# A mixture-of-experts stage whose gathered rows are turned by a DMA in every second tile

## The chip, the cores and the metric

The kernel runs on one core of a Trainium2 chip. The metric is the time of one execution on the device in microseconds; each figure is the median of several runs. The engines are TensorE (PE), VectorE (DVE), ScalarE (ACT), GpSimd (POOL) and SyncE (SP), which here only issues DMAs.

## The reference

```python
xn = _layernorm(x)                       # x: 4 x 512 tokens x 512
# attention: 32 heads, 8 key/value heads, head size 128, causal softmax, times w_o
# feed-forward, 8 experts, the top 2 of each token:
logits = xn @ W_gate + b_gate
_, top_idx = top_k(logits, 2)
y_all = relu(einsum('bsd,edh->bseh', xn, W_e) + b_e)
y = take_along_axis(y_all, top_idx[..., None], axis=2).mean(axis=2)
out = x + attention(xn) + y
```

All tensors are float32. The kernel gets near float32 precision from f16 matmuls: each value is split in a high and a low f16 part, and a product is made of three matmuls (high x high, high x low, low x high).

## The kernel before

It runs in three stages. The first normalises x, turns it, makes keys and values, and picks the experts. The second, the expert stage, works through NS = 39 tiles of 128 gathered token rows, sorted by expert. The third is the attention with the output projection, 32 iterations of four row blocks (i = 0 to 3), about 1,100 of 1,435 us.

A tile i of the expert stage goes through this chain:

1. GpSimd issues an indirect DMA (L531) that gathers 128 rows of 1024 f16 (high and low half of 512 values) from `xrows` in HBM into `xg`, a ring of three.
2. `slot_rows(i)`: TensorE turns the eight blocks of 128 x 128 (L1313) into a PSUM bank. In the profile the banks are called `outb` and `att`. Its end raises `xg_filled`, which also frees the slot of `xg` for the gather of tile i + 3.
3. `copy_xg(i)`: ScalarE copies the bank to `xgT` (L663), a ring of three, and raises `xgT_done`.
4. `expert_product(i)`: twelve matmuls of 512 columns (L1224, into the `sco` banks) raise `y_filled`.
5. VectorE scales and adds the bias (L1071, `y_out`), ScalarE applies the relu (`relu(i)`, L701, `relu_done`), SP stores the 256 KB of `y` to `yrows` in HBM (L414).

Each engine has its order written out. TensorE does product i, then `slot_rows(i + 2)`. ScalarE does `copy_xg(i + 2)`, then `relu(i)`. SP, whose DMAs all go through one hardware queue (q1 on the page), issues just ahead of the stage the first load of w_q (L389) and four loads of keys and values (L397, L401), 256 KB each; then the 39 stores, and behind the store of tile 15 a load of w_o (L393, 1 MB). After product 4 and in a few other places TensorE also does a tiny transpose and matmul for the scale of a weight (L1232), which wait for VectorE.

In the attention stage SP issues for each row block a transposing DMA (L426) from SBUF to SBUF; for i = 0 it is 128 x 1024 f16, for i = 1, 2 and 3 two, three and four times as wide. In its first part GpSimd gathers the rows of `yrows` (L548, L556, 256 KB each) and adds them to the result. In the profile, tensors of the two large SBUF areas are called `high_half` (with `xg`, `xgT`, `y`) and `low_half`.

Of the kernel before, what the change touches and what calls it, by code (L numbers as in the profile page):

```python
# [24 lines left out]
def attention_moe(nc, x, w_q, w_k, w_v, w_o, w_gate, b_gate, w_e, b_e, out):  # L25
# [12 lines left out]
    NS = (TOP * T + NE * (P - 1)) // P  # L38
    RING = 3
# [38 lines left out]
    def for_q(g):  # L78
        return 5 + 2 * g

    def for_o(g):
        return 6 + 2 * g
# [5 lines left out]
    with ctx:  # L88
# [6 lines left out]
        def sem(name):  # L95
            return ctx.enter_context(nc.semaphore(name))
# [41 lines left out]
        def hi_part(at, n, dt=F16):  # L138
            return high_half[:, at:at + n].bitcast(dt) if dt != F16 else high_half[:, at:at + n]
# [19 lines left out]
        xgT = hi_part(16384, 3072).rearrange("p (r s k c) -> p r s k c", r=RING, s=2, k=KT)  # L159
        xg = hi_part(20480, 3072).rearrange("p (r n) -> p r n", r=RING)  # L160
# [98 lines left out]
        we_hi, we_ready = sem("we_hi"), sem("we_ready")  # L259
        xg_loaded = [sem(f"xg_loaded{i}") for i in range(RING)]  # L260
        xg_filled, xgT_done = sem("xg_filled"), sem("xgT_done")
        y_filled, y_out, relu_done = sem("y_filled"), sem("y_out"), sem("relu_done")
        y_stored = [sem(f"y_stored{i}") for i in range(RING)]
        yg_loaded = [sem(f"yg_loaded{i}") for i in range(RING)]
# [35 lines left out]
        def tile_at(first, b):  # L300
            return {2 * QT * (b - 1) + first + i: b * QT + i for i in range(QT)}

        HI_AT, LOW_AT, TURN_AT, COPY_AT, ROW_AT = ({f: t for b in range(1, B) for f, t in tile_at(first, b).items()}
                                                  for first in (3, 4, 5, 6, 5))

        def q_turn(n):

            return n + 7 if 0 <= n + 7 < STEPS else None
# [19 lines left out]
        def _(sp):  # L328
# [63 lines left out]
            def load_group_o(g):  # L392
                sp.dma_start(stage_w.rearrange("p (r n) -> p r n", r=R),  # L393
                             wo_v[:, g * R:(g + 1) * R, :]).then_inc(group_loaded, 16)
# [5 lines left out]
            def load_v(it):  # L400
                sp.dma_start(vs[it % 2].rearrange("p t s d -> p t (s d)"),  # L401
                             vrows[it // B, it % B]).then_inc(v_loaded[it % 2], 16)
# [6 lines left out]
            for it in range(2):  # L409
                load_k(it)  # L410
                load_v(it)
            for i in range(NS):
                sp.wait_ge(relu_done, i + 1)
                sp.dma_start(yrows[i * P:(i + 1) * P, :], y[:, i % RING, :]).then_inc(y_stored[i % RING], 16)  # L414
                if i == 15:
                    sp.wait_ge(wq_ready, R)
                    load_group_o(0)
# [38 lines left out]
        def _(pool):  # L456
# [69 lines left out]
            for i in range(4):  # L526
                pool.wait_ge(xrow_stored[i], 16 * NT // 4)
            for i in range(NS):
                if i >= RING:
                    pool.wait_ge(xg_filled, i - RING + 1)  # L530
                pool.indirect_dma_start(out=xg[:, i % RING, :], out_offset=None, in_=xrows,  # L531
                                        in_offset=bass.IndirectOffsetOnAxis(ap=source[:, i:i + 1], axis=0)
                                        ).then_inc(xg_loaded[i % RING], 16)
# [62 lines left out]
        def _(act):  # L596
# [58 lines left out]
                               scale=cscale[:, WE[e]:WE[e] + 1]).then_inc(we_hi, 1)  # L655

            def copy_xg(i):
                act.wait_ge(xg_filled, i + 1)
                if i == 0:
                    act.wait_ge(we_ready, NE - 1)  # L660
                if i >= RING:
                    act.wait_ge(y_filled, i - RING + 1)
                act.activation(xgT[:, i % RING], xbank[i % RING].rearrange("p (s k c) -> p s k c", s=2, k=KT),  # L663
                               ACT.Copy).then_inc(xgT_done, 1)
# [34 lines left out]
            def relu(i):  # L699
                act.wait_ge(y_out, i + 1)  # L700
                act.activation(y[:, i % RING, :], y[:, i % RING, :], ACT.Relu, scale=0.5).then_inc(relu_done, 1)  # L701

            def group_q_hi(g, r):
                act.wait_ge(a_scaled, for_q(g) + 1)
                if g == 0:
                    act.wait_ge(kv_filled, FILLS_KV)
                if g >= 2:
                    act.wait_ge(q_filled, GROUP * (g - 1))
                src = stage_w.rearrange("p (k c) -> p k c", k=KT)[:, :, r * HEAD:(r + 1) * HEAD]
                act.activation(wq[g % 2][:, r, HI], src, ACT.Copy, scale=cscale[:, WQ[g]:WQ[g] + 1]).then_inc(wq_hi, 1)  # L710

            def group_o_hi(g, r):
                act.wait_ge(a_scaled, for_o(g) + 1)
                if g == 0:
                    act.wait_ge(kv_filled, FILLS_KV)
                if g >= 2:
                    act.wait_ge(out_filled, GROUP * (g - 1))
                src = stage_w.rearrange("p (r n) -> p r n", r=R)[:, r, :]
                act.activation(wo[g % 2][:, r, HI, :], src, ACT.Copy,
                               scale=cscale[:, WO[g]:WO[g] + 1]).then_inc(wo_hi, 1)  # L720

            for i in range(NS):
                if i + 2 < NS:
                    copy_xg(i + 2)
                relu(i)
                if i in (10, 11, 12, 13):
                    group_q_hi(0, i - 10)
                if i in (26, 27, 28, 29):
                    group_o_hi(0, i - 26)
# [489 lines left out]
        def _(pe):  # L1219
            def products(dst, pairs):  # L1220
                n = len(pairs)
                for i, (stat, mov) in enumerate(pairs):
                    for m, (a, b) in enumerate(PARTS):
                        ins = pe.matmul(dst, stat(a), mov(b), start=(i == 0 and m == 0),  # L1224
                                        stop=(i == n - 1 and m == len(PARTS) - 1))
                return ins

            def spread_turn(b, bank):

                n = BATCH[b][1]  # L1230
                pe.wait_ge(a_masked, b + 1)
                pe.transpose(turn_at(bank, n), abf[:, 0:n], identb[:, :]).then_inc(a_turned, 1)  # L1232

            def spread_all(b, bank):

                n = BATCH[b][1]
                pe.wait_ge(a_diag, b + 1)
                pe.matmul(spread_at(bank, n), onesb[:, :], diag[:, 0:n], start=True, stop=True).then_inc(a_spread, 1)
# [66 lines left out]
            def slot_rows(i):  # L1305
                pe.wait_ge(xg_loaded[i % RING], 16 * (i // RING + 1))
                if i == 0:
                    pe.wait_ge(routed, 1)
                    pe.wait_ge(source_ready, 1)
                if i >= RING:  # L1310
                    pe.wait_ge(xgT_done, i - RING + 1)
                for c in range(2 * KT):
                    ins = pe.transpose(xbank[i % RING][:, c * P:(c + 1) * P], xg[:, i % RING, c * P:(c + 1) * P],  # L1313
                                       ident[:, :])
                ins.then_inc(xg_filled, 1)
# [8 lines left out]
            for f in range(FILLS_KV):  # L1324
# [30 lines left out]
                if f in (58, 60):  # L1355
                    slot_rows((f - 58) // 2)

            def expert_product(i):
                e = pe.value_load(expi[0:1, i:i + 1], min_val=0, max_val=NE - 1)
                k = i % RING  # L1360
                if i == 0:
                    pe.wait_ge(we_ready, NE)
                if i < RING:
                    pe.wait_ge(kv_ready, FILLS_KV - KVB + i + 1)
                if i >= RING:
                    pe.wait_ge(y_out, i - RING + 1)
                pe.wait_ge(xgT_done, i + 1)
                products(ybank[k][:, :],
                         [(lambda a, c=c: xgT[:, k, a, c, :],
                           lambda b, c=c: we[:, bass.ds(e, 1), b, c * D:(c + 1) * D]) for c in range(KT)]  # L1370
                         ).then_inc(y_filled, 1)

            for i in range(NS):
                expert_product(i)
                if i + 2 < NS:
                    slot_rows(i + 2)
                if i == 4:
                    spread_turn(for_q(0), few)
                if i == 7:
                    spread_all(for_q(0), few)  # L1380
                if i == 20:
                    spread_turn(for_o(0), few)
                if i == 23:
                    spread_all(for_o(0), few)
# [108 lines left out]
```

## Time and profile before

| | |
|---|---|
| median of 3 runs | 1432.66 us (1432.15 to 1433.87) |
| the profiled execution | 1437.35 us, span 1435.1 us |
| TensorE / VectorE / ScalarE / GpSimd busy | 1371.9 / 966.6 / 862.8 / 333.9 us |
| mean granted TensorE clock | 0.992 |
| expert stage in the trace | product 0 starts at 216.8 us, product 38 ends about 336 us |
| HBM read, written | 71.06 MB, 35.39 MB |

The span reaches from the first to the last instruction; the profiled execution's own time is 2.3 us longer. Shares of busy time are means over stages with different limits. An issue of SP is listed with the time that it held SP; when the data landed is a number of its own, counted from the start of the issue.

### The profile page before, as it was taken

The page shows a single profiled execution, that of the slowest core. Times are in us where ns is not written, and L with a number is a line of the kernel's source. Part 1 is how long each engine was busy: PE and PEld are TensorE (multiplying, and loading weights), DVE is VectorE, ACT ScalarE, POOL GpSimd, SP SyncE. Part 2 cuts the span into 40 slices and gives each one's busy share as a digit, 9 for nine tenths or more (in the row PEclk, how much of TensorE's full clock was granted, in tenths as well). Part 3 has the DMA queues.
Part 4 walks back from the last instruction along what each step waited for, and adds up shares of the span by engine and source line. Part 5 has one row for each costly group of instructions (what it writes and reads, how often), then busy time and mean ns, then how long its engine had stood idle before and what let it go on. Part 6 is the DMA issues. An engine that isn't in the chain of part 4 may idle for free.

```text
span 1435.1 us, 22100 instructions
## 1 busy us (share of the span) xinstructions
PE 1371.9 (96%) x7463; PEld 666.9 (46%) x7463; DVE 966.6 (67%) x2688; ACT 862.8 (60%) x2063; POOL 333.9 (23%) x301
## 2 busy tenths in 40 slices
PE   4999799999997999999999999999999999999987
PEld 2554345554443444444444444444444444444443
DVE  6678543333877697677777777777667777777674
ACT  4562344554765666666767666666666676666662
POOL 1155512335146443030303031120303030303000
PEclk9999899999999999999999999999999999999999
DMA  5885246653749785645465565645464546555546
GB/s 199 276 281 169 73 140 207 204 173 114 155 91 175 124 161 89 137 91 117 89 130 104 113 133 103 132 89 118 89 140 89 118 94 132 101 112 111 106 81 184
DMA packets 396095, 191.79 MB, mean 134 GB/s; under 512 B 337168, under 2 KB 353552, under 8 KB 395856
## 3 DMA queue, kind: packets, MB, share of 16 engines
q1 hardware_dynamic: 390304, 171.76, 53.1%
q0 software_dynamic: 5680, 18.62, 5.0%
q8 instruction: 62, 1.02, 0.3%
q14 instruction: 49, 0.40, 0.1%
HBM read 71.06 MB, written 35.39 MB: 74 GB/s over the span
## 4 chain that ended last, share of the span: by engine, by line
PE 72%; DVE 11%; DMA 3%; ACT 1%; issue 1%; POOL 1%; SPq 0%; DVEq 0%
PE outb L1224 22%; PE gen L1224 18%; PE sco L1224 18%; PE att L1224 12%; DVE high_half L1141 4%; DMA low_half<-low_half 2%; DVE acc L1172 1%; DVE low_half L1181 1%; DVE low_half L1159 1%; DVE low_half L1154 1%; PE sco L1253 1%; DVE negmax L1147 1%; PE att L1313 1%; POOL high_half L521 1%; ACT high_half L738 1%
## 5 line engine op out<-in xcount | busy, mean ns | idle before, releaser
L738 ACT ACTIVATE high_half<-high_half,negmax,score_scale 128x32 f32<-128x32 f32 (+15 forms) x512 | 307.9, 602 | 237.5 <-DVE negmax L1147 235.3
L1141 DVE CUSTOM_DVE_ANT_0 high_half<-sco,causal 128x32 f32<-128x32 f32 (+15 forms) x512 | 197.8, 438 | 272.2 <-PE sco L1224 272.1
L1224 PE MATMUL gen<-xt,high_half 128*128 128x512 f16 x1632 | 375.5, 380 | 0.0
L1224 PE MATMUL outb<-high_half,low_half 128*128 128x512 f16 x1536 | 352.5, 379 | 16.9 <-DVE acc L1172 16.7
L491 POOL TENSOR_SCALAR high_half<-high_half,cscale 128x512 f32<-128x512 f32 x64 | 100.7, 1574 | 704.4 <-ACT high_half L710 360.9
L766 ACT ACTIVATE low_half<-high_half,rinv 128x32 f16<-128x32 f32 (+15 forms) x512 | 224.1, 510 | 56.1 <-DVE rinv L1189 56.1
L1181 DVE SCALAR_TENSOR_TENSOR low_half<-high_half,rinv,low_half 128x32 f16<-128x32 f32 (+15 forms) x512 | 253.2, 555 | 1.9 <-ACT low_half L766 1.9
L1224 PEld LDWEIGHTS outb<-high_half,low_half 128*128 128x128 f16 x1536 | 147.5, 98 | 207.7 <-issue 23.3
L1224 PE MATMUL att<-low_half,high_half 128*128 128x512 f16 x960 | 230.7, 382 | 10.6 <-DMA low_half<-low_half 10.6
L1224 PEld LDWEIGHTS gen<-xt,high_half 128*128 128x128 f16 x1632 | 158.5, 98 | 174.9 <-issue 1.9
L1224 PE MATMUL sco<-high_half,low_half 128*128 128x32 f16 (+15 forms) x1536 | 200.3, 279 | 3.1 <-DVE rowmax L1141 3.1
L1224 PEld LDWEIGHTS sco<-high_half,low_half 128*128 128x128 f16 x1536 | 121.3, 98 | 76.5 <-DVE rowmax L1141 9.3
L1224 PEld LDWEIGHTS att<-low_half,high_half 128*128 128x128 f16 x960 | 94.0, 98 | 126.0 <-DMA low_half<-low_half 12.1
L752 ACT ACTIVATE low_half<-att 128x512 f16<-128x512 f32 x128 | 75.6, 590 | 77.2 <-PE att L1224 77.1
L1224 PE MATMUL sco<-low_half,high_half 128*128 x468 | 107.2, 379 | 0.7 <-issue 0.7
L1172 DVE SCALAR_TENSOR_TENSOR acc<-outb,out_scale,acc 128x512 f32<-128x512 f32 x128 | 94.8, 741 | 8.4 <-PE outb L1224 8.4
L738 ACT ACTIVATION_READ_ACCUMULATOR high_half<-high_half,negmax,score_scale 128x1 f32 x512 | 95.5, 186 | 0.0
L1154 DVE TENSOR_TENSOR low_half<-gen,low_half 128x512 f16<-128x512 f32 x128 | 87.4, 683 | 7.9 <-ACT low_half L747 7.9
L1159 DVE TENSOR_TENSOR low_half<-att,low_half 128x512 f16<-128x512 f32 x128 | 87.1, 680 | 6.5 <-ACT low_half L752 6.5
L1071 DVE SCALAR_TENSOR_TENSOR high_half<-sco,cundo,high_half 128x512 f32<-128x512 f32 x39 | 29.3, 751 | 76.7 <-PE sco L1224 72.0
L640 ACT ACTIVATE high_half<-sco 128x512 f16<-128x512 f32 x48 | 28.6, 596 | 87.0 <-PE sco L1224 45.5
L747 ACT ACTIVATE low_half<-gen 128x512 f16<-128x512 f32 x128 | 73.5, 575 | 9.6 <-PE gen L1224 9.6
(144 smaller groups left out, 1093.7 us busy)
## 6 DMA issues: line engine op xcount, KB each, us to landing
yrows<-high_half SPq DMA_DIRECT2D x39, 256.0 KB, 2.8
vrows<-high_half SPq DMA_DIRECT2D x32, 256.0 KB, 3.1
krows<-high_half SPq DMA_DIRECT2D x32, 256.0 KB, 2.4
high_half<-in_L_attn_w_q_dram SPq DMA_DIRECT2D x8, 1024.0 KB, 5.8
high_half<-krows SPq DMA_DIRECT2D x32, 256.0 KB, 3.2
high_half<-vrows SPq DMA_DIRECT2D x32, 256.0 KB, 3.5
high_half<-in_L_attn_w_o_dram SPq DMA_DIRECT2D x8, 1024.0 KB, 6.5
low_half<-in_L_ffn_W_e_dram SPq DMA_DIRECT2D x6, 1024.0 KB, 8.1
```

The costliest lines, as they stand in the source:

```text
L491: pool.tensor_scalar(src, src, cscale[:, col:col + 1], None, ALU.mult).then_inc(pool_chain, 1)
L738: last = act.activation(row, row, ACT.Exp, bias=negmax[:, i, c:c + 1], scale=score_scale[:, (it // B) % 2:(it // B) % 2 + 1], accum_out=ro ...
L747: act.activation(qT[:, it % 2, HI, :, r, :], gen[qi % 2][:, :].rearrange("p (c q) -> p c q", q=CH), ACT.Copy).then_inc(q_hi, 1)
L752: act.activation(oT[:, m % QT, HI].rearrange("p r (c q) -> p c r q", c=CT), att[m % 2][:, :].rearrange("p (c r q) -> p c r q", c=CT, r=R), ...
L766: last = act.activation(ps_split[i][:, HI, c, 0:w], pr[i][:, at:at + w], ACT.Copy, scale=rinv[:, i, c:c + 1])
L1071: dve.scalar_tensor_tensor(out=y[:, i % RING, :], in0=ybank[i % RING][:, :], scalar=cundo[:, bass.ds(e + WE[0], 1)], in1=be[:, bass.ds(e, ...
L1141: ins = dve.tensor_tensor_reduce(pr[i][:, a:a + w], sco[SCORE_BANK[f % FILLS_IT]][:, at:at + w], causal[:, S - w:S], 1.0, LOWEST, ALU.add, ...
L1154: dve.tensor_tensor(qT[:, it % 2, LO, :, r, :], gen[qi % 2][:, :].rearrange("p (c q) -> p c q", q=CH), qT[:, it % 2, HI, :, r, :], ALU.sub ...
L1159: dve.tensor_tensor(oT[:, m % QT, LO].rearrange("p r (c q) -> p c r q", c=CT), att[m % 2][:, :].rearrange("p (c r q) -> p c r q", c=CT, r= ...
L1172: dve.scalar_tensor_tensor(out=a, in0=outb[:, :], scalar=out_scale[:, g % 2:g % 2 + 1], in1=a, op0=ALU.mult, op1=ALU.add).then_inc(out_add ...
L1181: ins = dve.scalar_tensor_tensor(out=ps_split[i][:, LO, c, 0:w], in0=pr[i][:, at:at + w], scalar=rinv[:, i, c:c + 1], in1=ps_split[i][:, H ...
L1224: ins = pe.matmul(dst, stat(a), mov(b), start=(i == 0 and m == 0), stop=(i == n - 1 and m == len(PARTS) - 1))
```

## The change

Tiles n = 3, 5, 7, ..., 37 (`by_dma(n)`) are no longer turned by TensorE and copied by ScalarE. SP issues a transposing DMA from `xg` straight to `xgT` instead. It stands in SP's order at the top of iteration i = n - 2, ahead of the store of tile n - 2; it waits for the gather of n and for product n - 3, the last reader of that slot of `xgT`. The product of such a tile waits for the DMA (`xgT_turned`), and so does the gather that takes the slot of `xg` next. The other tiles stay as they were, with their counts adapted.

```diff
+        xgT_turned = [sem(f"xgT_turned{i}") for i in range(RING)]
+        def by_dma(i):
+
+            return i > 2 and i % 2 == 1
+
+        def turned_before(i):
+            return sum(not by_dma(j) for j in range(i))
+
+        def dma_turned_before(i):
+            return sum(by_dma(j) for j in range(i % RING, i, RING))
...
             for i in range(NS):
+                n = i + 2
+                if n < NS and by_dma(n):
+                    sp.wait_ge(xg_loaded[n % RING], 16 * (n // RING + 1))
+                    sp.wait_ge(y_filled, n - RING + 1)
+                    sp.dma_start(xgT[:, n % RING].rearrange("p s k c -> p (s k) c"), xg[:, n % RING],
+                                 transpose=True).then_inc(xgT_turned[n % RING], 16)
                 sp.wait_ge(relu_done, i + 1)
                 sp.dma_start(yrows[i * P:(i + 1) * P, :], y[:, i % RING, :]).then_inc(y_stored[i % RING], 16)
...
             for i in range(NS):
-                if i >= RING:
-                    pool.wait_ge(xg_filled, i - RING + 1)
+                if i >= RING and by_dma(i - RING):
+                    pool.wait_ge(xgT_turned[i % RING], 16 * dma_turned_before(i))
+                elif i >= RING:
+                    pool.wait_ge(xg_filled, turned_before(i - RING + 1))
...
             def copy_xg(i):
-                act.wait_ge(xg_filled, i + 1)
+                act.wait_ge(xg_filled, turned_before(i + 1))
...
-                if i + 2 < NS:
+                if i + 2 < NS and not by_dma(i + 2):
                     copy_xg(i + 2)
...
                 if i >= RING:
-                    pe.wait_ge(xgT_done, i - RING + 1)
+                    pe.wait_ge(xgT_done, turned_before(i - RING + 1))
...
-                pe.wait_ge(xgT_done, i + 1)
+                if by_dma(i):
+                    pe.wait_ge(xgT_turned[k], 16 * dma_turned_before(i + RING))
+                else:
+                    pe.wait_ge(xgT_done, turned_before(i + 1))
...
                 expert_product(i)
-                if i + 2 < NS:
+                if i + 2 < NS and not by_dma(i + 2):
                     slot_rows(i + 2)
```

## Rows read from the trace of the kernel before

**Rows 1.** The page: engines' busy time, then the chain that ended last.
```profile
PE 1371.9 (96%) x7463; PEld 666.9 (46%) x7463; DVE 966.6 (67%) x2688; ACT 862.8 (60%) x2063; POOL 333.9 (23%) x301
...
PE 72%; DVE 11%; DMA 3%; ACT 1%; issue 1%; POOL 1%; SPq 0%; DVEq 0%
```

**Rows 2.** Busy time by stretch; last the granted clock, DMA share, GB/s.
```profile
600.00:732.00 132.00, 131.11 (x694) 63.24 (x693) 96.49 (x293) 88.27 (x232) 21.77 (x16) 1.00 0.55 111
280.00:336.00 56.00, 56.00 (x362) 29.58 (x361) 18.33 (x33) 30.27 (x41) 13.76 (x15) 1.00 0.49 157
422.00:436.00 14.00, 13.48 (x75) 6.35 (x73) 12.79 (x21) 7.75 (x18) 12.18 (x12) 1.00 0.70 148
441.00:465.00 24.00, 15.39 (x81) 7.43 (x79) 17.85 (x43) 9.41 (x28) 13.49 (x12) 0.89 1.19 178
```

**Rows 3.** Order of time, steady expert stage: start, us, instruction, [idle before <-releaser].
```profile
300.74 2.75 PE L1224 MATMUL sco<-low_half,high_half 128*128 x12
...
303.33 0.61 PE L1313 MATMUL att<-ident,high_half 128*128 128x128 f16 x8
...
303.78 2.75 PE L1224 MATMUL sco<-low_half,high_half 128*128 x12
303.98 1.02 ACT L663 ACTIVATE high_half<-att 128x1024 f16<-128x1024 f16 x1 [0.89 <-PE att L1313]
...
305.55 0.32 SPq L414 DMA_DIRECT2D yrows<-high_half  x1
...
331.11 5.34 PE L1224 MATMUL sco<-low_half,high_half 128*128 x24
```

**Rows 4.** DMA issues, attention stage, 600 to 732 us; last column median us to landing.
```profile
low_half<-low_half SPq DMA_TRANSPOSE x16, 4.3
```

**Rows 5.** DMA issues of 596.5 to 597.5 us (i = 0), no gathers near.
```profile
high_half<-krows SPq DMA_DIRECT2D x1, 256.0 KB, 3.1
low_half<-low_half SPq DMA_TRANSPOSE x1, 3.5
```

**Rows 6.** DMA issues of 359 to 360 us (i = 0), beside gathers.
```profile
low_half<-low_half SPq DMA_TRANSPOSE x1, 4.2
```

**Rows 7.** DMA issues of 640 to 641 us (i = 1, twice as wide), no gathers.
```profile
low_half<-low_half SPq DMA_TRANSPOSE x1, 4.3
```

**Rows 8.** DMA issues of 425 to 427 us (i = 1), beside gathers.
```profile
low_half<-low_half SPq DMA_TRANSPOSE x1, 6.9
```

**Rows 9.** DMA issues of 422 to 441 us: the gathers of GpSimd.
```profile
high_half<-yrows,slotu POOLq DMA_INDIRECT x7, 5.8
```

**Rows 10.** DMA issues of the expert stage, 280 to 336 us: the gathers.
```profile
high_half<-xrows,high_half POOLq DMA_INDIRECT x15, 3.5
```

**Rows 11.** DMA issues of 457 to 457.5 us (i = 0).
```profile
low_half<-low_half SPq DMA_TRANSPOSE x1, 12.8
```

**Rows 12.** Order of time, SP's queue, where the expert stage begins.
```profile
222.71 0.53 SPq L401 DMA_DIRECT2D high_half<-vrows  x1
223.28 1.64 SPq L414 DMA_DIRECT2D yrows<-high_half  x2
```

**Rows 13.** DMA issues of 223 to 224 us: the store of tile 0.
```profile
yrows<-high_half SPq DMA_DIRECT2D x1, 256.0 KB, 8.0
```

**Rows 14.** Order of time, TensorE: products 3 and 5.
```profile
225.87 2.75 PE L1224 MATMUL sco<-low_half,high_half 128*128 x12
...
233.57 2.76 PE L1224 MATMUL sco<-low_half,high_half 128*128 x12 [0.65 <-issue]
```

**Rows 15.** Order of time, TensorE in the attention stage, around two waits.
```profile
359.57 0.66 PE L1224 MATMUL sco<-high_half,low_half 128*128 128x384 f16 x3 [2.23 <-DVE rowmax L1141]
360.07 4.44 PE L1224 MATMUL gen<-xt,high_half 128*128 128x512 f16 x12
...
464.42 5.30 PE L1224 MATMUL att<-low_half,high_half 128*128 128x512 f16 x12 [8.01 <-DMA low_half<-low_half]
```

**Rows 16.** DMA issues of 271 to 273 us: the store of tile 16.
```profile
yrows<-high_half SPq DMA_DIRECT2D x1, 256.0 KB, 6.3
```

## The prediction

> **What bounds the kernel now.** I read the page first, then a table by stage, then the order of time in the expert stage. TensorE is busy for 96% of the span and carries 72% of the chain that ended last, with the attention stage's matmuls at its head [rows 1]. So time saved on TensorE counts if nothing else steps in front, and the later attention stage (131.1 of 132 us busy) passes an earlier or a later start on to the end [rows 2]. In the expert stage TensorE is busy in all of 56 us at a granted clock of 1.00 [rows 2]. The order of time shows why: one tile's twelve matmuls start at 300.74, eight transposes at 303.33, the next tile's matmuls at 303.78 [rows 3]. A tile takes 3.04 us and no engine makes TensorE wait. VectorE, ScalarE and GpSimd wait for TensorE instead.
>
> **What is removed.** Of the 39 tiles, n = 3, 5, ..., 37 lose their eight transposes: 18 tiles. Two expert products back to back, with no transposes between, take 5.34 us from the first start to the last end, one alone 2.75 [rows 3], so a product is 2.59 us and the transposes of a tile cost 3.04 - 2.59 = 0.445 us. All of it lies on the path: 18 x 0.445 = **8.0 us** saved. The 18 ScalarE copies of 1.02 us go as well; ScalarE sits idle 0.89 us for TensorE ahead of such a copy [rows 3], so they cover nothing and are worth nothing. They do bring the relu of the tile two before a turned one forward by a microsecond, which nothing waits for.
>
> **What is added: a deadline on SP's queue.** The transposing DMA of tile n is issued on SP at the top of iteration n-2, behind the y store of tile n-3, which waits for that tile's relu. Counted from the start of product n-3 (300.74): ScalarE's copy of tile n-1 starts at 303.98, behind it on ScalarE comes the relu, and the y store is issued at 305.55, 4.81 later, taking 0.32 [rows 3]. With the 0.04 us between two issues of SP (222.71 + 0.53 to 223.28 [rows 12]) the transpose is issued 4.81 + 0.32 + 0.04 = 5.2 us after product n-3 starts. TensorE wants it after three products and two sets of transposes, 3 x 2.59 + 2 x 0.445 = 8.65. The cover is 3.45 us, about 3.4 after a 0.1 us wake-up. If the landing takes L, tile n is late by s = L - 3.4. Product n-3 is an even tile and follows turned tile n-4, so lateness repeats from n-4 to n and not from n-2 to n: a late tile n also delays TensorE's arrival at n+2, whose transpose had been issued on time. The price is s once in two turned tiles, at most 9 times.
>
> **What L is.** The same shape, 128 x 1024 f16, is what the attention stage turns for i = 0. One such DMA issued right behind a 256 KB load landed in 3.5 us [rows 5]; one beside gathers landed in 4.2 [rows 6]. A DMA of twice that width took 4.3 alone [rows 7] and 6.9 beside gathers [rows 8], 1.6 times as long, which would make 5.6 of the 3.5. So the bounds are 3.5 and 5.6. The share of the DMA engines speaks for the middle: a tile's gather and store, 512 KB, use 0.49 x 3.04 = 1.5 us of all sixteen; 132 us of the attention stage hold 16 transposing DMAs [rows 2, 4], four iterations of 33 us, each with 1 + 2 + 3 + 4 units of 1024 columns and 1 MB of loads (k, v and its part of the weights): 0.55 x 33 = 18.2 us less 3.0 for the loads is 1.5 us a unit. Two tiles and one transpose then need 2 x 1.5 + 1.5 = 4.5 of 5.6 us, a share of 0.80; at 0.70 gathers landed in 5.8 instead of the 3.5 of today's expert stage [rows 2, 9, 10]. I take L = 4.4, nearer the row of this very shape, so s = 1.0.
>
> A transpose uses twice the DMA time of plain bytes: 1.5 us for 256 KB against 0.75 [rows 2]. The Trainium skill (Advanced Engine Details and Errata, "X-Bar Transpose (TRN2)") says that on this chip transposing DMAs are as fast as regular ones; in landing time the trace nearly agrees (3.5 against 3.1 for a load of as many bytes [rows 5]), in engine share it doesn't. By the rule the steady term of the sum would be 0; by the rows it is 7.
>
> **Where the queue is full at the start.** Up to 223.24 SP issues the 1 MB load of w_q and four 256 KB loads, and the y store of tile 0, at 223.28 behind these [rows 12], lands only after 8.0 us, at 231.3 [rows 13]. The transpose of tile 3 is the next thing on this queue (about 223.9). If it is served in order it can't land before 231.3; I add 1.3 us, one transpose's DMA share less the gathers of tiles 6 and 7, which now wait for it. TensorE, which today starts product 3 at 225.87 [rows 14], would start it at 232.7. An idle time of 8.0 us was followed by matmuls at about half speed, twelve in 5.30 us instead of 2.75, and one of 2.23 us by twelve in 4.44 [rows 15]: 2.6 and 1.7 us lost. Product 5 would then start at 232.7 + (2.59 + 2.6) + 2.59 + 0.44 + 0.3 for the spread = 241.2 against 233.57 today [rows 14], which is already 1.6 later than 225.87 and two tiles of 3.04, a gap that the new wait would cover. **+7.7 us**, in which the transposes saved at tiles 3 and 5 are counted. If the transpose were served beside the loads it would land at 223.9 + 3.5 = 227.4, and product 5 start at 233.4: -0.2.
>
> **The second burst.** Product 16 starts 11 tiles of 3.04 after 233.57 [rows 14], at 267.0, so its y store is issued at 271.8; with the 1 MB load of w_o ahead of it, it takes 6.3 us, to 278.1 [rows 16]. The transpose of tile 19 is right behind it. I let it land at 278.9; product 19 is due at 267.0 + 8.65 = 275.7: 3.3 us late with the wake-up, and 1.7 at the lower clock. **+4.9 us**, or nothing if it isn't served in order.
>
> **What else is moved.** GpSimd's gather of tile m waits, where m-3 is turned, for the DMA instead of for TensorE. TensorE wants that gather two products after product m-3 starts, 5.2 us; it lands in 3.5, up to 5.8 under load [rows 9, 10]. I cost it at 0 with the upper end 0.6 a pair; GpSimd's queue has nothing else in it, but the gather of the odd tile behind it follows 1.3 us later and has 7.8 us, since its transpose is not issued sooner. The y stores queue behind the transposes on SP; their banks have three tiles' time, 0.
>
> **The sum.** 16 x -0.445 = -7.1; +7.7; +4.9; steady, on the 7 pairs that the two bursts leave, 7 x 1.0 = +7.0. Together +12.5 us. The profiled execution took 1437.35 (span 1435.1), so the changed one's profile should show about 1450; the median of the runs, 1432.66, becomes **1445**.
>
> **Rivals.**
> - *Hidden after all (other side).* The transposes are served beside the loads and land in 3.5 us: s = 0.1. -7.1 - 0.2 + 0.7 = -6.6, 1426. For it: TensorE is all that binds the stage, and 3.5 was measured behind a load. Against: the y store that took 8.0 us. It decides where L stays under 3.4 and the first one lands before 227.4; with only the steady part hidden the sum is still +6.2, 1439.
> - *It cancels.* The bursts cost about 4 instead of 12.6 (first landing near 229, no half clock) and s stays near 0.4: -7.1 + 4 + 3, within 0.2% of 1432.66, which is about what a measurement here tells from no change.
> - *The DMA engines become the bound.* L = 5.6: s = 2.2, and idle of this length has cost 1.7 more at half clock [rows 15]: 7 x 3.9 = 27.3 in place of 7.0, +33, 1466. For it: from 441 to 465 the share passed 1 with one load, gathers and transposes together, gathers took 5.8 already at 0.70 [rows 9], and one transpose of this shape landed in 12.8 us there [rows 2, 11]. At 12.8 in every pair it would be 7 x 9.4 = 66, near 1504. Against: such a landing was seen only where the share was over 1. I give landings over 10 us 0.01 of the 0.20. The Trainium skill (VectorE: DVE Perf Modes, "The three transpose paths") gives 1309 ns for a 128 x 128 block through the DMA; eight one by one would be 10.5 us and the time near 1488, an estimate; the 3.5 us of eight blocks [rows 5] contradict it.
>
> **How the numbers follow.** Forecast 0.57 (its own range 1437 to 1456: steady term 0.7 to 14, bursts 1 us either way), DMA bound 0.20, hidden 0.13, cancels 0.10. Range 1430 to 1466: it leaves out about half of the hidden case and half of the DMA-bound one, 0.17. Faster by over 0.2%: 0.14 (hidden and a little of the cancelling case); within 0.2%: 0.09; slower: 0.77.
>
> **What would show it.** In the changed trace: product 3 starting near 232.7 behind a long wait for the DMA, followed by matmuls at half clock; a wait of 3 us at product 19; waits of about 1 us before every second turned product, each released by a DMA into the xgT tile; landing of these transposes at a median near 4.4; products back to back at 2.59 us where transposes are gone. I am wrong if product 3 starts before 228, if no wait of TensorE names the DMA after tile 21, or if the wait is for a gather; and if the stalls of the attention stage near 357 and 457 us change their size, which the sum takes as fixed.

## The result, and the profile after

The changed kernel is slower: 1453.41 us median (1450.88 to 1457.77, 4 runs) against 1433.26 for the kernel before (4 runs). The ratio is 1.0142, 95% interval [1.0112, 1.0171], so +20 us where +12.5 was forecast. The profiled execution took 1457.77 us, span 1456.0. All times compared in this document are of undisturbed executions; a single disturbed one (1612.21 us, in run 11) is left out of its ratio.

The page first, with the rows that answer to [rows 1]:

```profile
PE 1373.1 (94%) x7319; PEld 661.5 (45%) x7319; DVE 965.2 (66%) x2688; ACT 846.4 (58%) x2045; POOL 335.2 (23%) x301
...
PE 69%; DVE 11%; DMA 5%; ACT 2%; issue 1%; POOL 1%; SPq 0%; DVEq 0%
```

There are 144 matmul instructions fewer (18 x 8), and TensorE is busy for as long all the same (1371.9 us before): 7.2 us of half clock, below, nearly make up for the 8.0 us of transposes that are gone. The DMA's share of the chain rose from 3 to 5%. Who made TensorE wait in the expert stage (216 to 360 us; us in total, times, longest); before, no wait of TensorE in this stage named a DMA:

```profile
PE sco L1243 <- DMA high_half<-high_half: 20.9, 12, 6.1
PE att L1332 <- DMA high_half<-xrows,high_half: 1.3, 1, 1.3
PE sco L1243 <- DVE high_half L1090: 0.7, 1, 0.7
```

TensorE in order of time: the start of the stage, the stretch of the second burst and the longest waits behind it. The one row of GpSimd (POOL) is the gather that takes the place of tile 17. L1243 are the products (x24: two tiles), L1332 the transposes that are left; these rows answer to [rows 3, 14]:

```profile
224.68 0.61 PE L1332 MATMUL att<-ident,high_half 128*128 128x128 f16 x8
231.35 8.28 PE L1243 MATMUL sco<-low_half,high_half 128*128 x24 [6.05 <-DMA high_half<-high_half]
...
240.15 5.35 PE L1243 MATMUL sco<-low_half,high_half 128*128 x24
...
253.34 5.35 PE L1243 MATMUL sco<-low_half,high_half 128*128 x24 [1.21 <-DMA high_half<-high_half]
258.53 0.61 PE L1332 MATMUL outb<-ident,high_half 128*128 128x128 f16 x8
259.44 5.35 PE L1243 MATMUL sco<-low_half,high_half 128*128 x24 [0.31 <-DMA high_half<-high_half]
...
279.46 5.35 PE L1243 MATMUL sco<-low_half,high_half 128*128 x24 [0.67 <-DVE high_half L1090]
279.48 0.95 POOL L550 DMA_INDIRECT high_half<-xrows,high_half  x1 [4.01 <-DMA high_half<-high_half]
...
286.10 0.62 PE L1332 MATMUL att<-ident,high_half 128*128 128x128 f16 x8 [1.29 <-DMA high_half<-xrows,high_half]
...
289.47 8.22 PE L1243 MATMUL sco<-low_half,high_half 128*128 x24 [2.75 <-DMA high_half<-high_half]
...
325.15 5.35 PE L1243 MATMUL sco<-low_half,high_half 128*128 x24 [1.55 <-DMA high_half<-high_half]
...
346.99 6.79 PE L1243 MATMUL sco<-low_half,high_half 128*128 x24 [3.80 <-DMA high_half<-high_half]
```

Two products take 5.35 us after a wait of 1.21, but 8.28, 8.22 and 6.79 after waits of 6.05, 2.75 and 3.80: 7.2 us of half clock together. The wait of 0.67 at tile 17 (279.46) is put down to VectorE, whose instruction was the last to end before it. But the product needs VectorE's work on tile 14 only, done at 272.7. Its transposing DMA, issued at 274.21, landed after 5.0 us, and the gather that waits for the same DMA starts at 279.48: tile 17 waited for its DMA like the others. The first turned tile (231.35) waits for a DMA issued at 223.37, right behind the store of tile 0, issued at 222.83, that itself landed late. The DMA issues of 223 to 224 us, then those of 338 to 339 us (last column us to landing), then all transposes of the stage (x18, median):

```profile
yrows<-high_half SPq DMA_DIRECT2D x1, 256.0 KB, 7.3
high_half<-high_half SPq DMA_TRANSPOSE x1, 7.7
...
high_half<-xrows,high_half POOLq DMA_INDIRECT x2, 7.9
high_half<-high_half SPq DMA_TRANSPOSE x1, 8.2
...
high_half<-high_half SPq DMA_TRANSPOSE x18, 5.1
```

The median landing is 5.1 us, and now and then one takes 8, a gather beside it too, with no load near (338.6). The stretch of [rows 2], 280 to 336 us:

```profile
280.00:336.00 56.00, 48.25 (x250) 22.80 (x249) 17.53 (x30) 18.64 (x27) 15.10 (x16) 0.94 0.77 198
```

TensorE is busy in 48 of 56 us, at a clock of 0.94, and the DMA share went from 0.49 to 0.77.

Where the time went, by stage: from the first product to the first query matmul it was 216.76 to 336.29, 119.5 us, and is 216.47 to 359.24, 142.8 us: +23.2. What lies behind the stage took 1098.8 and takes 1096.8. The stage adds up from the starts: -8.0 for the transposes; +6.2 at tile 3 and 2.9 of half clock behind it; +8.1 from tile 17 to 19 (0.8 for tile 17's DMA, 1.5 for a gather, 2.9 for tile 19's DMA, 2.9 of half clock); +15.3 at the other turned tiles (13.9 in delays of 0.2 to 4.0 us, 1.4 of half clock); less 2.0 for small gaps of before; and 0.7 that I did not place.

### The profile page after: what moved, and what is told of

It reads as the page before. It is cut to its first block, busy times and chain, and to the rows that moved or that the text cites. A ratio compares the mean times of both kernels' runs of the same rounds, so it can differ in the third digit from the quotient of the medians.

```text
span 1456.0 us, 21794 instructions
## 1 busy us (share of the span) xinstructions
PE 1373.1 (94%) x7319; PEld 661.5 (45%) x7319; DVE 965.2 (66%) x2688; ACT 846.4 (58%) x2045; POOL 335.2 (23%) x301
## 4 chain that ended last, share of the span: by engine, by line
PE 69%; DVE 11%; DMA 5%; ACT 2%; issue 1%; POOL 1%; SPq 0%; DVEq 0%
PE outb L1243 22%; PE gen L1243 17%; PE sco L1243 16%; PE att L1243 12%; DVE high_half L1160 4%; DMA high_half<-high_half 3%; DMA low_half<-low_half 2%; DVE acc L1191 1%; DVE low_half L1200 1%; DVE low_half L1178 1%; DVE low_half L1173 1%; PE sco L1272 1%; DVE negmax L1166 1%; ACT high_half L757 1%; POOL high_half L538 1%
## 5 line engine op out<-in xcount | busy, mean ns | idle before, releaser
L1243 PE MATMUL gen<-xt,high_half 128*128 128x512 f16 x1632 | 373.8, 379 | 0.0
L1243 PE MATMUL outb<-high_half,low_half 128*128 128x512 f16 x1536 | 354.2, 380 | 16.1 <-DVE acc L1191 15.9
L1200 DVE SCALAR_TENSOR_TENSOR low_half<-high_half,rinv,low_half 128x32 f16<-128x32 f32 (+15 forms) x512 | 253.1, 555 | 1.9 <-ACT low_half L785 1.9
L1243 PEld LDWEIGHTS outb<-high_half,low_half 128*128 128x128 f16 x1536 | 147.9, 98 | 208.2 <-issue 26.1
L1243 PE MATMUL att<-low_half,high_half 128*128 128x512 f16 x960 | 230.7, 382 | 8.0 <-DMA low_half<-low_half 8.0
L1243 PEld LDWEIGHTS gen<-xt,high_half 128*128 128x128 f16 x1632 | 158.1, 98 | 173.8
L1243 PE MATMUL sco<-high_half,low_half 128*128 128x32 f16 (+15 forms) x1536 | 200.5, 279 | 4.3 <-DVE rowmax L1160 4.3
L1243 PEld LDWEIGHTS sco<-high_half,low_half 128*128 128x128 f16 x1536 | 121.2, 97 | 77.8 <-DVE rowmax L1160 10.9
L1243 PEld LDWEIGHTS att<-low_half,high_half 128*128 128x128 f16 x960 | 94.1, 98 | 123.2 <-DMA low_half<-low_half 9.5
L1243 PE MATMUL sco<-low_half,high_half 128*128 x468 | 111.7, 398 | 21.6 <-DMA high_half<-high_half 20.9
L1243 PEld LDWEIGHTS sco<-low_half,high_half 128*128 128x128 f16 x468 | 47.1, 102 | 79.0 <-issue 33.3
```

The lines of the kernel that those rows point to most:

```text
L1200: ins = dve.scalar_tensor_tensor(out=ps_split[i][:, LO, c, 0:w], in0=pr[i][:, at:at + w], scalar=rinv[:, i, c:c + 1], in1=ps_split[i][:, H ...
```

## Experiments

Each ran beside the kernel before, on one of two chips where that had medians of 1435.2 to 1436.3 us; so ratios are compared. The changed kernel was not run there again, so its 1.0142 comes from its own comparison. The first five tell apart the cover, the bursts, the traffic and the number of transposes.

**1. The DMA of tile n one iteration sooner**, ahead of the store of tile n-3:

```diff
-                n = i + 2
+                n = i + 3
```

> SP issues the transposing DMA of tile n one iteration sooner, ahead of the store of tile n-3 and not behind it; all else as in the changed kernel. Theory (deadline): the stalls come from a landing of about 5 us against a cover of 3.4. Issued right after product n-3 ends, 2.9 us after its start, the cover is 5.7, so the repeated waits (about 14 us and 1.5 of half speed) go but for the tiles behind the bursts of loads: 1436 to 1441. Rival (DMA engines as the bound): an earlier issue moves no bytes away, landings grow by what the issue gained, and it stays at 1449 or above.

1442.41 us against 1436.25, ratio 1.0035 [1.0019, 1.0051] where the change has 1.0142: some 15 us of the 20 are gone by moving one issue 2.4 us forward (2.8 us behind the start of product n-3 in place of 5.2). TensorE's waits for the DMA (third column longest), and the landing of the 18 transposes:

```profile
PE sco L1243 <- DMA high_half<-high_half: 13.2, 4, 4.9
...
high_half<-high_half SPq DMA_TRANSPOSE x18, 3.9
```

Four waits are left of twelve: tile 3 (4.80), 11 (1.27), 19 (4.91, behind the load of w_o) and 29 (2.19). The repeated ones went; what stays is the landings of 6.9 to 10.7 us. The time missed the forecast by 1.4 us. The run doesn't separate the cover from the landing, as the median landing fell too, from 5.1 to 3.9 us. Run 10 does that: its median of 4.7 us is above the old cover of 3.4, and its waits are gone. The place in the queue ahead of the store doesn't explain the 3.9 by itself: with the same early issue the medians were 4.4 in run 6 and 5.0 in run 8.

**2. Tiles 3, 5, 7 and 19 back to TensorE:**

```diff
-            return i > 2 and i % 2 == 1
+            return i > 8 and i % 2 == 1 and i != 19
```

> Tiles 3, 5, 7 and 19 go back to TensorE, the other 14 stay with the DMA. Theory (served in order behind the loads): the 6.2 us wait at tile 3 with its 2.9 of half speed and the 8 at 17 to 19 go, 1.8 us of transposes come back, and the repeated waits of the rest stay: 1438 to 1443. Rival (any first transpose in the queue waits, or the stall only moves to the next turned tile): above 1448.

1448.60 us (1438.59 to 1459.84), ratio 1.0080 [1.0056, 1.0104]. The waits at 3 and 19 are gone and the ratio fell by 0.6%, about 9 us, but the time lies just inside the rival's range (above 1448), not in the theory's. In the profile (its slowest run, 1459.84) TensorE still waits nine times for the DMA, 4.67 us at tile 11 and 5.11 at tile 33, for landings of 8.7 and 9.2 us with no load among the DMAs of that time:

```profile
257.77 7.96 PE L1243 MATMUL sco<-low_half,high_half 128*128 x24 [4.67 <-DMA high_half<-high_half]
...
339.02 8.29 PE L1243 MATMUL sco<-low_half,high_half 128*128 x24 [5.11 <-DMA high_half<-high_half]
```

The 3.4 us of cover lose against these wherever they fall, so leaving out the bursts gains less than the bursts' own rows say. How much of this the median execution (1448.60) has, its profile doesn't show.

**3. The kernel before with 18 unused transposes of the same rows**, into a free part of SBUF:

```diff
+                    sp.dma_start(scratch, xg[:, n % RING], transpose=True).then_inc(turned[n % RING], 16)
...
                 if i >= RING:
                     pool.wait_ge(xg_filled, i - RING + 1)
+                if i >= RING and by_dma(i - RING):
+                    pool.wait_ge(turned[i % RING], 16 * dma_turned_before(i))
```

Left out of this excerpt, here and in run 4: as all 18 write the same place, SP also waits for each of these DMAs before it issues the next, and VectorE waits for all of them before the attention stage's first mask.

> The kernel before, with the same 18 transposing DMAs issued at the same places into an unused part of SBUF; TensorE and ScalarE turn every tile as before and no product waits for the DMA, only the gather that reuses the slot does. Theory (the wait for the landing is the cost, the traffic is not): 1433 to 1438, the excess from the gather of tile 6 that waits for the DMA of tile 3. Rival (traffic itself slows the stage): above 1445.

1450.91 us (1442.89 to 1457.73), ratio 1.0107 [1.0073, 1.0141]: the expectation of the theory failed. TensorE turns all tiles itself and waits, not for a transpose but for gathers; who waited, and the longest of them in order of time:

```profile
POOL high_half L548 <- DMA high_half<-high_half: 73.0, 14, 10.9
...
PE outb L1333 <- DMA high_half<-xrows,high_half: 7.1, 4, 4.4
...
235.07 1.03 PE L1333 MATMUL outb<-ident,high_half 128*128 128x128 f16 x8 [4.40 <-DMA high_half<-xrows,high_half]
```

Either traffic made the gathers late, or GpSimd's new wait did. The next run of this kind tells.

**4. The same with another source** (the turned activations), so that no gather waits for the DMA:

```diff
-                    sp.dma_start(scratch, xg[:, n % RING], transpose=True)
+                    sp.dma_start(scratch, xt[:, HI, 0, 0:1024], transpose=True)
...
-                if i >= RING and by_dma(i - RING):
-                    pool.wait_ge(turned[i % RING], 16 * dma_turned_before(i))
```

> The kernel before with 18 unused transposing DMAs as in the run before, but of another tensor (the turned activations), so that not even a gather waits for them: traffic alone. If the 12 us of waits for gathers in the run with unused DMAs came from the gathers' new wait for the transposes: within 3 us of the kernel before. If they came from the traffic (gathers and stores landing later): 8 us or more over it, with the same waits of TensorE for gathers.

1432.34 us, ratio 0.9985 [0.9970, 1.0000]: traffic alone costs nothing. The stretch from 240 to 330 us, first in the kernel before, then here:

```profile
240.00:330.00 90.00, 90.00 (x592) 47.87 (x590) 32.35 (x57) 51.08 (x68) 26.45 (x28) 1.00 0.56 181
...
240.00:330.00 90.00, 90.00 (x597) 48.30 (x596) 31.65 (x55) 49.73 (x67) 25.58 (x27) 1.00 0.96 228
```

TensorE is busy in all of 90 us with a DMA share of 0.96. So the cost in run 3 was the wait of the gather, and the DMA engines are no bound at 0.96. The transposes landed in 4.7 us (median) here too, but no gather and no product waited for them. The two rows also price a transpose: the share rose by 0.40 of 90 us, 36 us, for about 15 transposes (one in 6.07 us), so some 2.4 us of all sixteen engines each, an estimate, where the prediction had 1.5.

**5. Half as many transposes**, every fourth tile:

```diff
-            return i > 2 and i % 2 == 1
+            return i > 2 and i % 4 == 3
```

> Tiles 3, 7, 11, ..., 35 (9) are turned by the DMA, the others by TensorE. Saves 4.0 us of transposes in place of 8.0. Theory (each chain of four tiles pays its own lateness, cover still 3.4 us): landings of 4.4 to 5 leave 1 to 1.6 us at each of the 9 and the burst at tile 3 costs its 9 us: 1447 to 1453, little below the changed kernel or equal. Rival (load on the DMA engines sets the landing): half the transposes land in 3.5 to 3.8, the repeated waits are gone, 1437 to 1443.

1451.27 us, ratio 1.0094 [1.0075, 1.0113], in the theory's range. With half of the DMAs TensorE waits eight times, 15.3 us, of which 5.9 at tile 3. The median landing is 4.1 us: shorter than the 5.1 of the change, longer than the rival's 3.5 to 3.8. The waits, then the product of tile 11:

```profile
PE sco L1243 <- DMA high_half<-high_half: 15.3, 8, 5.9
...
259.73 4.45 PE L1243 MATMUL sco<-low_half,high_half 128*128 x12 [2.08 <-DMA high_half<-high_half]
```

**6. Runs 1 and 2 together**, 14 tiles, issued early.

> Both edits together: the transposing DMA issued one iteration sooner, and tiles 3, 5, 7 and 19 left to TensorE, 14 by DMA. Theory (deadline plus load bursts): 6.2 us saved, most waits gone, 1430 to 1436 where the kernel before gives 1436. Rival (load on the DMA engines stretches landings now and then beyond any cover of 5.7): a few waits of 2 to 5 us with half speed behind them stay, 1438 to 1446.

1435.34 us (1424.84 to 1444.04) against 1435.17, ratio 1.0019 [0.9996, 1.0041]: the upper end of the theory's range; it just gives back what it costs. Its profiled execution, the fastest of the ten (span 1422.9), has no wait of TensorE for a transposing DMA and one of 1.46 us for a gather.

**7. Gathered rows in four slots**, turned ones in three, the DMA where the change has it. The gather behind a turned tile gets a tile more.

```diff
-        xg = hi_part(20480, 3072).rearrange("p (r n) -> p r n", r=RING)
+        xg = hi_part(20480, 4096).rearrange("p (r n) -> p r n", r=XR)        # XR = 4
```

> The changed kernel with four slots for the gathered rows only, so that the gather behind a transposing DMA has one tile more; turned rows stay in three slots, the DMA is issued where the changed kernel issues it, all 18 tiles. If the products' own wait for the landing sets the time (cover 3.4 against 5): 1448 to 1454, little under the changed kernel. If the gathers' new wait, which cost 15 us in the run with unused DMAs, is what costs: 1438 to 1442.

1456.24 us, ratio 1.0139 [1.0112, 1.0166], a little over the range and no different from the change. No wait of TensorE names a gather in its profile, and those for the transposes are 24.5 us. In the changed kernel the products' wait for the landing sets the time; the gathers hide behind it.

**8. Four slots for gathered rows and the early issue.**

> The same four slots for gathered rows, and the DMA issued one iteration sooner: both covers grow, all 18 tiles. Between the run with the early issue alone (+5 us) and the four slots of both rings (-5 us): 1434 to 1441. It still pays for the landing of tile 3 behind the loads.

1440.97 us, ratio 1.0037 [1.0022, 1.0053], as run 1. One wait of its profile, at tile 33, matters below:

```profile
328.86 5.35 PE L1245 MATMUL sco<-low_half,high_half 128*128 x24 [3.05 <-DMA high_half<-high_half]
```

**9. The early issue, and tile 3's DMA ahead of the burst of loads:**

```diff
+            sp.wait_ge(xg_loaded[0], 16 * 2)
+            sp.wait_ge(y_filled, 1)
+            sp.dma_start(xgT[:, 0].rearrange("p s k c -> p (s k) c"), xg[:, 0],
+                         transpose=True).then_inc(xgT_turned[0], 16)
             load_group_q(0)
```

> As the run with the early issue (three slots, 18 tiles), but the DMA of tile 3 is issued ahead of the load of w_q and the four loads of keys and values. Theory (the queue is served in order): it lands before product 3 is due, the 4.8 us wait with 1.7 of half speed goes, 1434 to 1438. Rival (transposes are slow beside loads wherever they stand in the queue, since loads and transposes share the engines): no more than 2 us gained, 1440 to 1443.

1442.88 us (1429.82 to 1446.44), ratio 1.0047 [1.0022, 1.0073]. Ahead of the loads the DMA landed in 4.4 us and product 3 started on time, so the place in the queue did decide its landing. But the gain was nil, as the rival had it, for another reason: the burst now caught the next ones.

```profile
224.25 5.34 PE L1247 MATMUL sco<-low_half,high_half 128*128 x24
230.90 0.62 PE L1336 MATMUL outb<-ident,high_half 128*128 128x128 f16 x8 [1.31 <-DMA high_half<-xrows,high_half]
...
234.14 0.27 PE L1255 MATMUL gen<-identb,abf 128*1 128x128 bf16 x1 [2.62 <-DVE abf L827]
235.01 7.61 PE L1247 MATMUL sco<-low_half,high_half 128*128 x24 [0.60 <-DMA high_half<-high_half]
...
283.83 1.03 PE L1336 MATMUL att<-ident,high_half 128*128 128x128 f16 x8 [5.99 <-DMA high_half<-xrows,high_half]
```

Product 3 runs at 224.25, but a gather, VectorE (which had waited 3.39 us for the store of tile 0) and the DMA of tile 5, which took 9.4 us to land, hold product 5 to 235.01. The longest wait of this profile is another: at 283.83, behind the load of w_o, TensorE waits 5.99 us for a gather that took 11.2 us to land.

**10. Four slots for both, the DMA issued right after product n-4**, 17 tiles from tile 5 on:

```diff
-                n = i + 2
+                n = i + 4                 # waits for y_filled >= n - XR + 1
...
-            return i > 2 and i % 2 == 1
+            return i > 4 and i % 2 == 1
```

> Four slots in place of three for the gathered and the turned rows, and the transposing DMA of tile n issued right after product n-4, tiles 5, 7, ..., 37 (17) by DMA. Cover 3.4 becomes about 8.8 us for the landing, the gather gets a tile more too. Theory (deadline): all waits but a start-up one are hidden and 7.6 us are saved: 1428 to 1433 where the kernel before gives 1436. Rival (DMA engines as the bound): at a share of 0.8 to 0.9 gathers and stores fall behind anyway, 1438 or more.

1429.48 us against 1435.17, ratio 0.9967 [0.9946, 0.9988]: faster than the kernel before, in the theory's range. In the profile the stage takes 115.3 us in place of 119.5. It saves the 7.6 us of 17 tiles' transposes and loses 1.2 us in a wait and 1.7 at half clock at tile 5. That wait is the only one for the DMA that is left, though the transposes land hardly sooner (4.7 us in the median, at a share of 0.88):

```profile
PE sco L1247 <- DMA high_half<-high_half: 1.2, 1, 1.2
...
232.49 7.04 PE L1247 MATMUL sco<-low_half,high_half 128*128 x24 [1.21 <-DMA high_half<-high_half]
```

**11. Its control, four slots and no tile by DMA.**

> The same four slots with no tile turned by DMA: the control of the run before. Every theory: as the kernel before within 2 us, since there TensorE never waits for a gather.

1435.58 us against 1435.17, ratio 1.0008 [0.9998, 1.0019]; the slots alone give nothing.

**12. Four slots, two of three tiles by DMA**, from tile 5 on:

> Four slots of both rings with two of three tiles by DMA from tile 5 on (23 tiles; 5.8 to 10.2 us of transposes saved). Traffic rises to a share near 1. If a DMA engine share up to 1 is free, as the unused transposes suggest: 1426 to 1430. If landings now pass the cover of 8.8 or the gather of a tile is late: 1432 or more.

1428.41 us against 1435.90, ratio 0.9941 [0.9918, 0.9964], the lowest median of all, in the range of free traffic; the interval overlaps with that of run 10. The stretch from 240 to 330 us has a share of 1.03; the second row is tile 20:

```profile
240.00:330.00 90.00, 83.67 (x439) 39.73 (x438) 31.99 (x57) 33.01 (x48) 24.95 (x27) 0.98 1.03 237
...
279.07 4.45 PE L1247 MATMUL sco<-low_half,high_half 128*128 x12 [4.12 <-DMA high_half<-high_half]
```

This profile is the slowest of the four executions (1436.33 us). Its one long wait is behind the load of w_o, where a transpose took 12.5 us to land, more than the cover of 8.8.

## Why the prediction was right or wrong, point by point

- **What bounds the kernel, and the 8.0 us saved**: right. Products without transposes between follow at 2.59 us, and once the waits were hidden the 0.445 us a tile came back: run 10 saved 4.7 us by its ratio, and 17 x 0.445 less the 2.9 lost at tile 5 is 4.7.
- **The deadline on SP's queue**: right, and shown by run 1 (issue 2.4 us sooner, 15 of 20 us back) and run 10 (cover 8.8, faster than before) against its control, run 11. That lateness is paid once in two turned tiles holds for their sum: by the starts, the pairs 7 and 9, 11 and 13, 15 and 17, 21 and 23, 25 and 27, 29 and 31 lose 1.4 to 1.9 us each, and 5.1 less 3.4 is 1.7. It is split over both tiles (0.5 and 1.4 at tiles 7 and 9), where the prediction had one of them on time.
- **The landing L**: the step that was mis-sized. 4.4 was taken, between the bounds 3.5 and 5.6; the median is 5.1, and the wake-up behind a landing about 0.25 us (product 9 starts at 253.34, its DMA landed at 253.1), not 0.1. Landings of 8.2 and 8.3 us occurred, which the steady term had no place for; the one at tile 35 alone cost 4.0 us and 1.4 of half clock. The steady term came to 16.1 us, tile 17 included, in place of 7.0. One premise of L was too low as well: a transpose took 2.4 us of the sixteen engines (run 4) and not 1.5.
- **The start of the stage**: right in place and size. Product 3 at 231.35 (forecast 232.7), half clock behind it 2.9 (2.6), product 5 at 240.15, 6.6 us later than before (7.7).
- **The second burst**: right in place, too small. 7.3 us in place of 4.9: tile 19 was late by 2.9 (3.3), the half clock cost 2.9 (1.7), and 1.5 is a wait for the gather of tile 20, which the prediction had at 0.
- **GpSimd's gather at 0**: nearly right for this kernel (one wait of 1.3 us, which is also a sign of being wrong that the prediction named; run 7 shows that it doesn't set the time), wrong as a statement on the cover. Where the products don't wait, the same wait costs 15 us (run 3, with run 4 to exclude the traffic). It is covered by the products' stall, which the prediction did not say.
- **The DMA engines as the bound**: refuted by run 4. It had 0.20 and a price of 33 us; what was right in it is the slower landing, not the bound. Beside the gathers of the changed kernel the stores of as many bytes, in the same queue, land in 2.7 us, the transposes in 5.1. The Trainium skill (Advanced Engine Details and Errata, "X-Bar Transpose (TRN2)") has transposing DMAs as fast as regular ones. The trace of this stage does not agree with it, by these two numbers.
- **The later stage**: taken as fixed, it took 2.0 us less in the profiled execution. The stall before 464.42 [rows 15] did change, from 8.01 to 5.39 us, one of the signs of being wrong; the other, 2.23, stayed at 2.24. Over all these profiles the later stage ranged from 1092 to 1100 us, so nothing more is read into that. That it brought the total nearer to the forecast is luck: the expert stage alone cost 23.2 us where the sum had 12.5.

What stays open is why a landing takes 7 to 9 us now and then, away from the loads; no run here singles it out. In both landings over 8 us of the changed kernel (280.81 and 338.60) one packet of an instruction queue (q8) fell in the flight, but one fell in the landing of 4.7 us at 300.17 too: a lead, not a cause. Whether the long landings also make the times vary is not shown: those of runs 2, 6 and 9 spread over 17 to 21 us, those of run 5 over 4, and those of the kernel before over 11.

## What to carry to other kernels

When work moves from an engine that does it in order to a DMA, count first from where the DMA can be issued to where its result is due, with everything ahead of it in its queue, and hold that against its landing under the traffic of that stage and not alone. Each buffer that the DMA now releases is a second deadline of the same kind; a traffic-only experiment (the same DMA with nobody waiting) and a wait-only one tell them apart. Where the cover is short, one more slot and an earlier issue are worth more than fewer DMAs: here transposes by DMA went from +1.4% to -0.3% (17 tiles) and -0.6% (23).

## What the runs showed of the hardware

- A busy share of the 16 DMA engines of 0.96 left TensorE unhindered in all of 90 us (run 4); here the share alone said little of a bound.
- In the changed kernel waits of TensorE up to 1.55 us were followed by products at full clock, those of 2.75 us and more by some at half: 2.9 us lost after 2.75 and after 6.05, 1.4 after 3.80. The loss does not grow with the wait, and the length of the wait does not decide it: in run 8 a wait of 3.05 us was followed by products at full clock (5.35 for two), in run 5 one of 2.08 by a loss of 1.7 (4.45 in place of 2.75). In run 10 two short waits close together (0.64 and 1.21 us, tile 5) were followed by a loss of 1.7 too.
- Landings of this 256 KB transpose ranged from 3.0 to 10.7 us in the expert stage of run 1 and reached 12.5 in run 12; the two long ones were behind the load of w_o. In the changed kernel the gather beside a landing of 8.2 us took 7.9.
